# The gated product of the last stage moves from VectorE to GpSimd, two batches ahead

### What does this kernel compute?

```python
def fp4_quant_dequant(x):
    xb = x.reshape(shape[:-1] + (shape[-1] // BLOCK, BLOCK))
    scale = jnp.max(jnp.abs(xb), axis=-1, keepdims=True) / 6.0
    scale = jnp.maximum(scale, jnp.float32(1e-12))
    idx = jnp.searchsorted(_MID, jnp.abs(xb / scale))
    return (_GRID[idx] * jnp.sign(xb / scale) * scale).reshape(shape)

def fp4_linear(x, w):
    return jnp.einsum('bsk,nk->bsn', fp4_quant_dequant(x), fp4_quant_dequant(w))

gate = fp4_linear(x, w_gate)     # 128 -> 352
y = fp4_linear(x, w_up)          # 128 -> 352
h = jax.nn.silu(gate) * y
return fp4_linear(h, w_down)     # 352 -> 128
```

### What does the change do?

`h` becomes a pair of buffers. GpSimd makes the product of batches 0 and 1 behind the first two `scale_x`, and in the loop that of batch b+2 behind `scale_h` of batch b. VectorE's `quantise` no longer makes it and waits for `h_made`, which GpSimd now raises.

```diff
-        silu, up, h = pair("silu", [P, TPB, W3]), pair("up", [P, TPB, W3]), sb("h", [P, TPB, W3])
+        silu, up, h = pair("silu", [P, TPB, W3]), pair("up", [P, TPB, W3]), pair("h", [P, TPB, W3])
...
+                def gate_h(b, i):
+                    pool.wait_ge(bent, b + 1)
+                    nc.gpsimd.tensor_tensor(h[i][:, :, :], silu[i][:, :, :], up[i][:, :, :], ALU.mult).then_inc(h_made, 1)
+
                 for i in range(2):
                     scale_x(i, i)
+                for i in range(2):
+                    gate_h(i, i)
                 with pool.Fori(0, B // 2 - 1) as b2:
                     for i in range(2):
                         pool.wait_ge(x_turned, b2 * 2 + (i + 1))
                         scale_x(b2 * 2 + (i + 2), i)
                         scale_h(b2 * 2 + i, i)
+                        gate_h(b2 * 2 + (i + 2), i)
...
-                blocks = h[:, :, :].rearrange("p t (k e) -> p (t k) e", e=BLK)
+                blocks = [part[:, :, :].rearrange("p t (k e) -> p (t k) e", e=BLK) for part in h]
...
                 def quantise(b, i, first=False):
-                    dve.wait_ge(bent, b + 1)
-                    nc.vector.tensor_tensor(h[:, :, :], silu[i][:, :, :], up[i][:, :, :], ALU.mult).then_inc(h_made, 1)
                     dve.wait_ge(h_made, b + 1)
-                    fp4_scales(nc, order, blocks, scale[i][:, :], inv[:, :])
-                    fp4_levels(nc, order, blocks, rep(inv[:, :], 2, BLK), level[i][:, :, :], grain[:, :, :], last=False)
+                    fp4_scales(nc, order, blocks[i], scale[i][:, :], inv[:, :])
+                    fp4_levels(nc, order, blocks[i], rep(inv[:, :], 2, BLK), level[i][:, :, :], grain[:, :, :], last=False)
```

### What does the profiler show before the change?

The page is one execution under the profiler, slowest core; times in us unless marked ns, Lnnn a source line. Parts: engine busy times, 40 slices in busy tenths (PEclk is TensorE's granted clock), DMA queues, the critical chain, the costliest instruction groups (busy, mean ns, idle before and its releaser), DMA issues. The chain is left out here.

```text
span 992.4 us, 19166 instructions
## 1 busy us (share of the span) xinstructions
PE 673.5 (68%) x6876; PEld 513.2 (52%) x6876; DVE 649.3 (65%) x1830; ACT 342.1 (34%) x782; POOL 372.8 (38%) x513
## 2 busy tenths in 40 slices
PE   1677777788765648999999780643777733596674
PEld 1266555565544536777777670422655522265453
DVE  3863788878866637777777535661545648794785
ACT  1754111212121445666666321210133312452331
POOL 1450444444422563445463163553225540030231
PEclk9889666655677867999999995665888975888896
DMA  2000000000003000300002141722374332000000
GB/s 51 1 1 12 2 2 3 2 3 3 2 2 70 5 5 1 113 10 8 5 8 70 43 149 50 142 78 69 92 198 141 104 113 58 1 1 1 5 21 16
DMA packets 66287, 41.24 MB, mean 42 GB/s; under 512 B 11888, under 2 KB 64192, under 8 KB 66208
## 3 DMA queue, kind: packets, MB, share of 16 engines
q1 hardware_dynamic: 62432, 32.43, 13.0%
q0 software_dynamic: 3776, 7.78, 2.3%
HBM read 26.72 MB, written 13.47 MB: 40 GB/s over the span
## 5 line engine op out<-in xcount | busy, mean ns | idle before, releaser
L1765 DVE TENSOR_REDUCE l1a_low_top<-l1a_score 128x2 f32<-128x512 f32 (+1 forms) x96 | 66.2, 689 | 56.3 <-PE l1a_score L1642 54.9
L1733 ACT ACTIVATE l1a_weights<-l1a_score,l1a_low_top 128x128 f32<-128x128 f32 (+1 forms) x256 | 89.6, 424 | 37.8 <-DVE l1a_low_top L1765 32.2
L1597 POOL TENSOR_TENSOR l1a_q_of<-l1a_q_rows,l_quad_of 128x1024 fp32r<-128x1024 f32 x32 | 59.8, 1893 | 38.1 <-ACT l1a_q_rows L1722 38.1
L1639 PE MATMUL l1a_score<-l1a_k_rows,l1a_q_of 128*128 128x128 f32 (+1 forms) x256 | 53.3, 313 | 21.5 <-ACT l1a_weights L1733 9.8
L1788 DVE COPY l1a_weightsT<-l1a_flip 128x512 f32<-128x512 f32 x96 | 65.5, 682 | 1.1 <-PE l1a_flip L1677 0.8
L1277 POOL DMA_INDIRECT l_done<-l2e_done,l2r_rows x47 | 45.0, 957 | 55.3 <-DVE l2e_done L2480 41.9
L1677 PE MATMUL l1a_flip<-eye,l1a_weights 128*128 128x128 f32 x384 | 59.5, 279 | 0.1
L1639 PEld LDWEIGHTS l1a_score<-l1a_k_rows,l1a_q_of 128*128 128x128 f32 x256 | 38.6, 202 | 36.9 <-ACT l1a_weights L1733 20.1
L1677 PEld LDWEIGHTS l1a_flip<-eye,l1a_weights 128*128 128x128 f32 x384 | 47.5, 145 | 3.1 <-issue 0.8
L827 POOL TENSOR_TENSOR l0s_shared<-l0s_own,l0s_grown 128x512 f32<-128x512 f32 x16 | 18.1, 1133 | 76.1 <-ACT l0s_grown L817 76.1
L1260 POOL DMA_INDIRECT l_rows<-l2r_sent,l2r_slot x32 | 30.7, 960 | 40.9 <-POOLq L2103 17.9
(11 more groups left out here) (528 smaller groups left out, 1987.0 us busy)
## 6 DMA issues: line engine op xcount, KB each, us to landing
l2e_wgu<-in_l_wgu SPq DMA_DIRECT2D x47, 128.0 KB
l1e_w<-in_l_w SPq DMA_DIRECT2D x46, 128.0 KB
l_rows<-l2r_rows SPq DMA_DIRECT2D x1, 3055.0 KB, 16.8
l2e_wd<-in_l_wd SPq DMA_DIRECT2D x47, 64.0 KB
l2r_rows<-l_rows SPq DMA_DIRECT2D x3, 780.0 KB, 7.2
l2e_mixed<-l_done SPq DMA_DIRECT2D x8, 256.0 KB, 4.6
l_rows<-l1r_rows SPq DMA_DIRECT2D x1, 1483.5 KB, 10.8
l1r_rows<-l_rows SPq DMA_DIRECT2D x3, 387.0 KB, 4.2
```

The costliest lines, as they stand in the source:

```text
L1597: nc.gpsimd.tensor_tensor(q_of[i][:, 4 * g:4 * g + 4, :], rep(q_rows[:, g, :], 1, 4), rep(lat.quad_of[:, 0, 0:4], 2, L), ALU.mult).then_in ...
L1639: nc.tensor.matmul(bank[:, n * width:(n + 1) * width], q_of[i][:, h, tile * P:(tile + 1) * P], k_rows[i][:, h // 4, 0:width], start=n == 0 ...
L1733: last = nc.scalar.activation(weights[s % 2][:, n * width:(n + 1) * width], score[s % 2][:, n * width:(n + 1) * width], ACT.Exp, bias=low_ ...
L1765: nc.vector.tensor_reduce(low_top[:, s % 2, 0:len(heads)], score[s % 2][:, :].rearrange("p (h k) -> p h k", k=key_tiles * P), AX.X, ALU.ma ...
```

### What were the times without the change?

| | |
|---|---|
| median of 3 runs | 994.05 us (993.87 to 998.24) |
| profiled execution | 994.12 us, span 992.4 us |
| busy TensorE | 673.5 us (68%) |
| busy VectorE | 649.3 us (65%) |
| busy ScalarE | 342.1 us (34%) |
| busy GpSimd | 372.8 us (38%) |
| first instruction of the stage, last add | 915.16 us, 989.72 us |

### Faster or slower?

The edit cost 0.99% of the run time.

The changed kernel takes 1007.20 us (median of 11 runs, 998.98 to 1017.48) against 994.61 us for the kernel before (11 runs). The ratio is 1.0099, 95% interval 1.007 to 1.0127: 9.8 us slower, 7.0 to 12.6. The comparison leaves disturbed runs out, so it gives less than the distance of the medians.

A forecast was written before the change was run, and what follows sets the result against it. A ring of TensorE and ScalarE was taken to set the last stage's turn, with a second ring through GpSimd after the change. Start 3.1, turns 1.2 and clock 0.2 make 4.5 us: 998.6 us, range 996.4 to 1002.0.

The forecast's parts named there:

- A ring of TensorE and ScalarE: Last stage, `up` copy to next `up` copy: these two engines alone set the 7.31 us turn; sparing VectorE 0.89 us shortens none.
- a second ring of 7.6 us: GpSimd in the turns: `up` ready, product, scaling of x, then 5.06 us; 0.3 us more in each of four turns, 1.2 us.
- The product takes 1.7 us: GpSimd's product, sized like the scaling of h at 1.38 to 1.97 us, with VectorE working beside about half of it.
- counted as 0.62 us: Scaling of x on GpSimd, behind the product in the second ring: 0.62 us.
- The start loses 3.1 us: Start of the last stage: scaling x for batch 2 waits behind batch 1's product, so its `up` comes at 932.8, not 929.74.
- the 5.06 us from transposing x to `up`: Last stage, TensorE's transpose of x to the next `up`, 957.64 to 962.70; taken as the same 5.06 us after the change.
- 0.2 us go to a clock that stays low a little longer: TensorE's clock in the last stage: may stay low a little longer, 0.2 us added to the sum.
- the way named to the other side: Batch 2 to 3 turn shifts into high clock, returning most delay; product 1.38 us, turns 7.3: about 994.5 us, no separate chance.
- The tail stays: End of the last stage: VectorE waits there for `result`, so no change but a few tenths that GpSimd may gain.

### Why was the prediction wrong?

The forecast was 998.6 us with a range of 996.4 to 1002.0, 4.5 us slower. Measured were 1007.20 us as median and 9.8 us more by the ratio. The direction was right, the size half of it.

**Main cause.** GpSimd's product costs VectorE more than it takes off it, and x queues behind it. Over the stage VectorE was spared eight products of 0.89 us, 7.1 us, and the rest of its instructions grew by 8.9 us: a step of 0.53 us (one of the two one-input steps, called grain steps, in finding the levels) that started just behind GpSimd's product of 1.67 us took up to 1.99 us. The grain steps hold 6.2 of the 8.9 us; 2.5 are a small step that now runs beside GpSimd's scaling of h. The stage took 75.0 us before and 82.4 after. With x scaled ahead of the product, so that it no longer stood behind it, the stage still took 78.1 us, 3.1 more than before; the other 4.3 us come only with the order of the change.

The run that shows the hold by itself left VectorE's product where it was and let GpSimd multiply spare buffers of the same size, with no other engine waiting for the result and x not late: the stage went from 75.0 to 82.6 us, VectorE's busy time in it from 53.6 to 63.5 us (1.3 of it two fills), and the kernel took 1.03% longer. With the product cut to 16 of 352 columns and x scaled ahead of it, all grain steps were back at 0.53 us and the stage took 70.5 us, where the whole product took 78.1; about 3.9 of these 7.6 us, an estimate, are owed to TensorE's clock, which stayed high in a turn that ran low before.

The Trainium skill, page "SBUF — State Buffer", section "Who interferes with whom", says that VectorE in a two-port mode contends with GpSimd for a shared pair of ports, that whichever issues first has the pair for the whole instruction while the other blocks, and that a VectorE instruction with two inputs from SBUF contends with a GpSimd instruction that reads SBUF. The traces agree in both directions: the product that started 0.06 us ahead held a grain step for the rest of its 1.67 us, and where a two-input step of VectorE started 0.06 us ahead of the product (943.42 and 943.48), that step kept its 0.89 us and the product took 2.37. In which mode the grain steps ran, no row shows.

Step by step:

- *A ring of TensorE and ScalarE sets the turn, the time from one batch to the next, and VectorE's 0.89 us shorten no turn.* Right for the kernel before: its turns of 7.31 us held no VectorE step, and with the small product they were 7.2 to 7.3 us again. Wrong for the kernel after, and this is the step that failed: VectorE was taken to get lighter and to leave the path. The steps that the product held back made its row the one that ends last: with x scaled ahead its adds stood 8.0 us apart in place of 7.3, and the stage was 3.1 us longer than before. In the changed kernel itself the adds of batches 3, 4 and 5 waited for VectorE's own steps and no longer for `result`.
- *The scaling of x stands behind the product and makes a second ring of 7.6 us, 1.2 us in four turns.* Right in its mechanism. From the copy of `up` of batch 2, ScalarE's last step in the front of a batch, to that of batch 7 the stage lost 1.6 us. The ring took 7.4 to 7.8 us in the last three turns, and 8.0 us in one in which the product took 2.26 us beside a step of VectorE.
- *The product takes 1.7 us.* Right by luck: it was put between the 1.38 and 1.97 us of another instruction of this size, with VectorE beside it half of the time, while the product took 1.67 us even when VectorE did nothing, and 2.16 to 2.37 in the three batches in which VectorE came first. It was counted only as GpSimd's own time, and what it does to the engine beside it was left out. The same happened to the scaling of x, counted as 0.62 us, which took 0.90 behind a grain step that had been held.
- *The start loses 3.1 us, and 0.2 us go to a clock that stays low a little longer.* Mis-sized: the start lost 4.65 us. The mechanism was right (TensorE waited 4.09 us for the scaling of x), but the 5.06 us from transposing x to `up` became 6.5: TensorE, after this pause, had a granted clock of 0.50 from 929.7 to 932.6, and its first matmul pairs took 1.54 and 1.38 us in place of 0.86 and 0.76.
- *The low clock of the turn from batch 2 to 3 may move into a stretch of high clock and give most of the delay back.* This was the way named to the other side, and it did not come: one turn still ran low, a batch later, 10.88 us at a mean clock of 0.69 against 11.10 us at 0.69. It did come when GpSimd waited for the front of each batch as in the change but the product stayed on VectorE: there the turn took 7.24 us at 1.00.
- *The tail stays, since VectorE waits there for `result`.* Wrong by 1.2 us, and this is the same failed step. The grain step of batch 6 took 1.88 us beside the product of batch 7, so the add of batch 5 came on VectorE's own time and no longer on that of `result`.
- *What the order is worth.* With x scaled ahead of the product everywhere the stage fell from 82.4 to 78.1 us, so 4.3 of its 7.4 us needed the new order. The waits alone, with the product left on VectorE, cost 1.0 us, but 3.9 us of a delay of 4.0 came back in the turn that ran at the full clock. The parts do not add up (1.0 and 3.1 against 7.4): the low clock is one part of that, and whether late levels of VectorE are another is not shown.
- *The sum.* In the stage 7.4 us stand against the 4.5 forecast. The start gives 1.5 of the difference, the turns 0.4 and the tail 1.2, less the 0.2 put down for the clock.

What stays open: the stage explains 7.4 us of 9.8. The profiled execution was 1.0 us later ahead of the stage, and over all runs the interval is 7.0 to 12.6 us. In all seven kernels that were timed against the one before, the whole time grew by about 2 us or more beyond what the stage did, in two of them, with four runs each, by 9 to 13 us; what costs this is not known. Stage lengths come from one profile of each kernel, and part of their differences is the clock, which fell at other places in each: in the kernel before the turn from batch 2 to 3 took 11.10 us at a mean granted clock of 0.69, with the small product 7.23 us at 1.00.

### What carries over to other kernels?

Before elementwise work goes from VectorE to GpSimd, look at what VectorE does at the moment in which GpSimd will do it: in these traces a two-input step of 0.89 us and one-input steps of 0.53 and 0.19 us that started inside GpSimd's product ended only after it, and the busy time of VectorE grew although it had fewer instructions. GpSimd's queue is in order, so a long instruction that waits for a late input belongs behind the short ones that others need early. A product of spare buffers that nobody reads shows the hold before the move is made, but it does not price the move, as VectorE keeps its own product and x is not late: here it cost 7.6 us in the stage, the move 3.1 with x ahead and 7.4 without.

### What did the runs show of the hardware that was not expected?

- A small step is held as long as a large one. A step on 128x44 that takes 0.19 us took 1.71 when it came together with GpSimd's product, a two-input step of 0.89 us took 2.25. The reduction over 704 columns, with one input, ran 0.88 us beside GpSimd's scaling of h, which kept its 1.39 us.
- Two instructions 0.06 us apart exchange the loss: 1.5 us on VectorE if GpSimd is first (0.53 to 1.99), 0.7 us on GpSimd if VectorE is (1.67 to 2.37).
- A GpSimd instruction can get faster by the move of another: the scaling of h went from 1.97 to 1.39 us in seven of eight batches, since VectorE's product no longer started just ahead of it.
- In untouched code ahead of the stage the profiles differ by up to 17.7 us, far more than the change, so that the stage's own length, one profile of each, was needed beside the whole times.
- TensorE's low clock can fall into another turn when nothing in that turn was changed: the same turn took 11.10 us at a mean of 0.69 in the kernel before and 7.24 us at 1.00 when GpSimd did the same work with longer waits.
